# A two-layer decoder on one core: four-part operand stacks, values two steps at a time, and rounding shared by three engines

### What is the reference?

```python
qkv = (x @ qkv_w + qkv_b).reshape(b, t, 3, H, DH)      # H = 16, DH = 16; then softmax(q k) v
...
def act_quant(x):
    scale = 127.0 / jnp.clip(jnp.max(jnp.abs(x), axis=-1, keepdims=True), 1e-05)
    return jnp.clip(jnp.round(x * scale), -128, 127) / scale
def bit_linear(x, w):                                   # w rounded to -1, 0, 1 likewise
    return jnp.einsum('bsd,hd->bsh', xq, wq)
# feed-forward: bit_linear(256 -> 1024), depthwise conv over the rows, silu, act_quant, bit_linear(1024 -> 256)
```

### What was edited?

- The query stack is written as four parts (middle, middle again, low, high), the key stack too (low, middle, high, high again). Only one part is copied, by GpSimd or ScalarE. The loads of a head become two DMAs of 48 rows; in one of them the source repeats the high part.
- The first loads of an attention start for each 48 rows as their parts are there. The cross-attention's keys are loaded pair by pair through the same function, and its queries three pairs ahead of the attention and the rest during it.
- In the own attention the values of two steps are taken together, and the ring of exponentials has 6 places in place of 4 (in all three attentions).
- In the feed-forward TensorE spreads the scales a second time, ScalarE copies them to SBUF, GpSimd scales tiles 1 and 3 and rounds tile 3, ScalarE rounds 0, 2 and 1, VectorE does the rest. The order of the products is 0, 2, 1, 3 to 7.
- The second projections go key, query, key, query by halves, the first of them between the transposes of the feed-forward's rows; the attention behind them no longer waits on entry.
- Filler matmuls: 26 become 14 ahead of the cross-attention, 9 become 2 after the second projections, 12 become 2 between the transposes, 6 + 6 become 4 + 4 + 4 in the feed-forward.
- One 256 x 256 weight (`wide_q`) is loaded in each batch and no longer resident.

```diff
+PROBS = 6
...
-    def value(pair, s):
-        pieces = [("value", pair, s)]
-        if s == len(steps) - 1:
+    def values(pair, s):
+        pieces = [("value", pair, s + n) for n in range(together)]
+        if s + together == len(steps):
...
-            while sum(len(steps[later]) for _, later in held[1:]) >= 2:
-                value(*held.pop(0))
+            while sum(len(steps[later]) for _, later in held[together:]) >= 2:
+                values(*held[0])
+                held = held[together:]
...
+        Q_MIDDLE, Q_MIDDLE_TOO, Q_LOW, Q_HIGH = range(4)
+        K_LOW, K_MIDDLE, K_HIGH, K_HIGH_TOO = range(4)
...
-            entered(pe)
-            busy_tensor(wait, 7)
+            if entered:
+                entered(pe)
+                busy_tensor(wait, 7)
...
-                nc.sync.dma_start(A.q_pair[0:ROWS, slot, h, :], q_cut[r + DH * h:r + DH * (h + 1), :, k, :]) \
-                    .then_inc(*up(LOADED[2 * slot + h], A.tag, pair, by=16))
+                src, dst = q_cut[r + DH * h:r + DH * (h + 1), :, k, :], A.q_pair[:, slot, h, :]
+                if low is not True:
+                    nc.sync.dma_start(dst[0:UPPER, :], spread(src[:, Q_HIGH], 1, 3)).then_inc(*up(LOADED[2 * slot + h], A.tag, pair, by=16))
+                if low is not False:
+                    nc.sync.dma_start(dst[UPPER:ROWS, :], src[:, Q_MIDDLE:Q_LOW + 1]).then_inc(*up(LOADED[2 * slot + h], A.tag, pair, by=16))
...
-        def double_queries(engine, k, *event):
-
-            engine.tensor_copy(q_cut[:, 3:5, k], q_cut[:, 0:2, k])
-            engine.tensor_copy(q_cut[:, 5, k], q_cut[:, 0, k]).then_inc(*up(*event))
...
+        def high_again(cut, n, tag):
+            k, half = divmod(n, 2)
+            nc.gpsimd.tensor_copy(half_of(cut[:, K_HIGH_TOO], k, half), half_of(cut[:, K_HIGH], k, half)).then_inc(*up("part_again", tag, "k", n))
...
-            busy_tensor(6, 0)
-            for mm in range(NH):
-                pe.wait_ge(*at(QUANTISED[by_scalar_rounded(mm)], mm))
+            for i in range(NT):
+                ins = nc.tensor.matmul(flat_banks(0, 2)[:, P * i:P * (i + 1)], widen(q_scale[:, i:i + 1], P), ident[:, :], start=True, stop=True)
+                if i % 4 == 3:
+                    ins.then_inc(*up("rows_spread", "again", i // 4))
+            pe.wait_ge(*at("scales_copied", 1))
+            for mm in HIDDEN_ORDER:
+                pe.wait_ge(*at(QUANTISED[rounder_of(mm)], mm))
...
-                if mm == 0:
-                    busy_tensor(6, 0)
+                if mm in HIDDEN_ORDER[0:3]:
+                    busy_tensor(4, 0)
             busy_tensor(26)
             for j in range(NT // 2):
                 turn_tensor("feed", j)
                 if j == 1:
-                    busy_tensor(12)
+                    second_unit_tensor(0)
+                    busy_tensor(2)
...
+        GPSIMD_SCALED, SCALAR_ROUNDED, GPSIMD_ROUNDED = (1, 3), (0, 2, 1), 3
+        HIDDEN_ORDER = (0, 2, 1, 3, 4, 5, 6, 7)
...
+        def feed_gpsimd():
+            for mm in GPSIMD_SCALED:
+                pool.wait_ge(*at("scales_copied", 1))
+                ins = nc.gpsimd.tensor_tensor(conv[:, mm, :], conv[:, mm, :], absolute[:, 0, :], ALU.mult)
+                if mm == GPSIMD_ROUNDED:
+                    pool_own(ins)
+                    nc.gpsimd.tensor_scalar(hq[:, mm, :], conv[:, mm, :], ROUND, ROUND, ALU.add, ALU.subtract).then_inc(*up(QUANTISED["gpsimd"], mm))
+                else:
+                    ins.then_inc(*up("hidden_scaled_too", mm))
...
+            for half in range(2):
+                act.wait_ge(*at("rows_spread", "again", half))
+                nc.scalar.copy(absolute[:, 0, HALF * half:HALF * (half + 1)], bank(half)).then_inc(*up("scales_copied", half))
+            for mm in SCALAR_ROUNDED:
+                act.wait_ge(*at("hidden_scaled_too" if mm in GPSIMD_SCALED else "hidden_scaled", mm))
...
-            for mm in range(NH):
-                ins = nc.vector.tensor_tensor(conv[:, mm, :], conv[:, mm, :], flat_banks(6, 2), ALU.mult)
-                if by_scalar_rounded(mm):
-                    ins.then_inc(*up("hidden_scaled", mm))
-                else:
-                    own(ins)
-                    nc.vector.tensor_scalar(hq[:, mm, :], conv[:, mm, :], ROUND, ROUND, ALU.add, ALU.subtract).then_inc(*up(QUANTISED[0], mm))
+            for mm in HIDDEN_ORDER:
+                if mm not in GPSIMD_SCALED:
+                    nc.vector.tensor_tensor(conv[:, mm, :], conv[:, mm, :], flat_banks(6, 2), ALU.mult).then_inc(*up("hidden_scaled", mm))
+            for mm in HIDDEN_ORDER:
+                if rounder_of(mm) == "vector":
+                    dve.wait_ge(*at("hidden_scaled", mm))
+                    nc.vector.tensor_scalar(hq[:, mm, :], conv[:, mm, :], ROUND, ROUND, ALU.add, ALU.subtract).then_inc(*up(QUANTISED["vector"], mm))
...
-        second_units = [(name, k, half) for k in range(KD) for name in ("k", "q") for half in range(2)]
+        second_units = [(name, k, half) for k in range(KD) for half in range(2) for name in ("k", "q")]
...
-            busy_tensor(9, 0)
+            busy_tensor(2, 0)
...
-            busy_tensor(26, cross_banks[0])
+            busy_tensor(14, cross_banks[0])
...
-            heads_tensor(second_heads, second_banks_free, 0)
+            heads_tensor(second_heads, None, 0)
```

More of the change, by code:

```diff
@@ L207, in attention_plan @@
             held.append((pair, s))
-            while sum(len(steps[later]) for _, later in held[1:]) >= 2:
-                value(*held.pop(0))
-    for which in held:
-        value(*which)
+            while sum(len(steps[later]) for _, later in held[together:]) >= 2:
+                values(*held[0])
+                held = held[together:]
+    for which in held[::together]:
+        values(*which)
     while late:
@@ L560, in build_program @@
         wide_v = area.take(2, D)
+        wide_q = area.take(KD, D)
         area.at = WIDE_AT
@@ L591, in ring @@
             def ring(self):
-                by, n, had = {}, 0, [None] * 3
+                by, n, had = {}, 0, [("second_rest", 4 + j) if self.tag == "second" else None for j in range(3)]
                 for kind, *key in self.plan:
@@ L616, in build_program @@
                                            (47, ("late", "low", 2)), (51, ("late", "low", 3))] +
-                                          [(n, ("late", "doubles", i)) for i, n in enumerate((37, 41, 54, 58))] +
-                                          [(n, ("fill", 1)) for n in (1, 3, 5, 9, 11, 15, 17, 19, *range(24, 31, 2))]),
+                                          [(n, ("fill", 1)) for n in (1, 3, 5, 9, 11, 15, 17, 19, *range(24, 31, 2))], 2),
                                     Heads("cross", CTX, True, 10, q_more_pairs, context_keys, V_ctx, (), [(n, ("fill", 1 if n < 15 else 10)) for n in range(16)]),
@@ L881, in heads_sync @@
                 minus_ones(a)
-            if a == "second":
-                keys_ready(0)
-                load_keys(A, 0)
+            if a == "own":
                 queries_ready(0)
-                load_queries(A, 0)
-                for pair in (1, 2):
-                    load_keys(A, pair)
-                    load_queries(A, pair)
-            else:
[L892 to L899, removed]
+                for pair in range(A.slots):
+                    load_queries(A, pair)
+                for low in (False, True):
+                    keys_ready(0, low)
+                    load_keys(A, 0, low)
+                for pair in range(1, A.slots):
+                    load_keys(A, pair)
+            else:
+                if a == "cross":
+                    for pair in range(PAIRS_OF_HEADS):
+                        keys_ready(pair // 4)
+                        load_keys(A, pair)
+                else:
+                    for low in (False, True):
+                        keys_ready(0, low)
+                        load_keys(A, 0, low)
+                for low in (False, True):
+                    queries_ready(0, low)
+                    load_queries(A, 0, low)
+                for pair in range(1, SLOTS):
+                    if a == "second":
+                        load_keys(A, pair)
+                    load_queries(A, pair)
             if a == "own":
@@ L908, in heads_sync @@
                         sp.wait_ge(*at("scored", a, A.last_of(pair - A.slots, A.ns - 1)))
+                    if a == "second" and pair == PAIRS_OF_HEADS - 2:
+                        for loaded in range(PAIRS_OF_HEADS - SLOTS, PAIRS_OF_HEADS):
+                            for h in range(2):
+                                sp.wait_ge(*at(LOADED[2 * (loaded % SLOTS) + h], a, loaded))
+                        nc.sync.dma_start(wide_q, io["wide_q"]).then_inc(*up("wide_q_landed", by=16))
                     nc.sync.dma_start(A.q_pair[ROWS:MORE_ROWS, slot].rearrange("p h (i c) -> p (h i) c", c=P), top_rows[0:PARTS * TH, pair % 2, :]) \
```

(112 more changed lines are left out.)

122 lines of the change are left out of this document (49 added, 73 removed).

### Where does the old version spend its time?

How to read it: one execution, slowest core, us unless ns; L and a number is a source line. 1 busy time by engine, 2 the same in 40 slices (tenths; PEclk the granted TensorE clock), 3 DMA queues, 4 the chain that set the end, 5 groups by cost and what they waited for, 6 DMA issues and landing times.

```text
span 3355.1 us, 46975 instructions
## 1 busy us (share of the span) xinstructions
PE 3191.1 (95%) x17720; PEld 1713.3 (51%) x17720; DVE 2323.0 (69%) x4331; ACT 1782.8 (53%) x2551; POOL 634.7 (19%) x1166
## 2 busy tenths in 40 slices
PE   6999889999999989999999998999999999899999
PEld 4444433378644443337864444334786444433477
DVE  7856688556685578856678557885667855788555
ACT  3565546643456555664355555566424655556632
POOL 0322010024132201012403120100340321020033
PEclk9999999999999999999999999999999999999999
DMA  3212011023121202111312020120231202021023
GB/s 138 51 34 39 1 34 34 11 65 114 32 52 26 40 1 38 30 35 53 115 38 43 18 40 1 39 39 25 63 105 42 40 17 39 5 44 30 10 84 96
DMA packets 118101, 147.74 MB, mean 44 GB/s; under 512 B 25384, under 2 KB 75920, under 8 KB 117596
## 3 DMA queue, kind: packets, MB, share of 16 engines
q1 hardware_dynamic: 117876, 144.74, 18.1%
HBM read 74.25 MB, written 4.46 MB: 23 GB/s over the span
## 4 chain that ended last, share of the span: by engine, by line
PE 51%; DVE 8%; ACT 4%; issue 2%; DMA 1%; SPq 1%; POOL 0%; DVEq 0%; ACTq 0%
PE psum L1908 13%; PE psum L708 9%; PE psum L674 8%; PE psum L646 7%; PE psum L1000 4%; DVE small L796 3%; ACT work L756 2%; PE psum L939 1%; PE psum L717 1%; PE psum L500 1%; DMA work<-work 1%; PE psum L481 1%; PE psum L929 1%; SPq L863 1%; PE psum L1734 1%
## 5 line engine op out<-in xcount | busy, mean ns | idle before, releaser
L796 DVE TENSOR_REDUCE small<-psum 128x1 f32<-128x512 f32 (+6 forms) x1856 | 1136.7, 656 | 210.2 <-PE psum L646 175.9
L756 ACT ACTIVATE work<-psum 128x1024 f32<-128x1024 f32 (+5 forms) x1024 | 918.3, 935 | 419.4 <-PE psum L674 317.4
L646 PE MATMUL psum<-work 96*128 96x512 bf16 (+4 forms) x2688 | 655.7, 308 | 32.8 <-DVE small L796 16.2
L1908 PE MATMUL psum<-rounded_work 128*128 128x512 f32 x2592 | 602.0, 394 | 9.9 <-DVE rounded_work L1994 6.5
L674 PE MATMUL psum<-work 99*128 99x512 bf16 (+4 forms) x2048 | 564.2, 358 | 6.9 <-ACT work L756 4.0
L1908 PEld LDWEIGHTS psum<-rounded_work 128*128 128x128 f32 x2592 | 489.9, 190 | 116.0 <-DVE rounded_work L1994 8.3
L708 PE MATMUL psum<-work 128*32 128x512 f32 (+4 forms) x4480 | 532.3, 528 | 1.6 <-ACT work L756 1.4
L646 PEld LDWEIGHTS psum<-work 96*128 96x128 bf16 x2688 | 233.5, 97 | 544.4 <-DVE small L796 332.2
L674 PEld LDWEIGHTS psum<-work 99*128 99x128 bf16 (+1 forms) x2048 | 178.5, 97 | 199.3 <-ACT work L756 63.1
L2009 ACT CAST rounded_work<-work 128x512 fp32r<-128x512 f32 x144 | 89.4, 621 | 344.5 <-DVE work L2050 321.7
L846 POOL CAST small<-small 128x16 bf16<-128x16 f32 x96 | 18.8, 196 | 1156.2 <-DVE small L803 586.8
(11 more groups left out here) (297 smaller groups left out, 3765.2 us busy)
## 6 DMA issues: line engine op xcount, KB each, us to landing
work<-work SPq DMA_DIRECT2D x320, 192.0 KB, 4.3
work<-combine SPq DMA_DIRECT2D x64, 512.0 KB, 4.1
work<-in_w_gate SPq DMA_DIRECT2D x64, 128.0 KB, 3.5
work<-in_w_up SPq DMA_DIRECT2D x64, 128.0 KB, 3.5
work<-in_w_down SPq DMA_DIRECT2D x64, 128.0 KB, 3.8
work<-in_x SPq DMA_DIRECT2D x8, 512.0 KB, 4.9
out<-x SPq DMA_DIRECT2D x8, 512.0 KB, 2.9
work<-work SPq DMA_DIRECT2D x64, 28.9 KB, 2.0
```

The source lines that it names most:

```text
L646: ins = nc.tensor.matmul(dst[:, c * n:(c + 1) * n], A.q_pair[0:ROWS, slot, h, P * i:P * (i + 1)], A.k_of(pair, h)[0:ROWS, s0:s0 + n], star ...
L756: nc.scalar.activation(probs[0:size, n % 4, :, 0:P * many], banks(2 * (n % 2), 2)[0:size, :, 0:P * many], ACT.Exp, scale=DH ** -0.5).then_ ...
L796: nc.vector.tensor_reduce(tops[:, pair % 2, places[0]:places[-1] + 1:step], src, AX.X, ALU.max) \
L1908: ins = nc.tensor.matmul(dst, a_parts[i], b_parts[j], start=start and n == 0, stop=stop and n == 2, skip_group_check=True)
```

### How fast was the old version?

| | before |
|---|---|
| median of 3 runs, us | 3355.86 (3347.55 to 3356.82) |
| the profiled execution's own time, us | 3356.7 |
| its span, us | 3355.1 |
| TensorE matmul busy, us (share) | 3191.1 (95%) |
| VectorE busy, us (share) | 2323.0 (69%) |
| ScalarE busy, us (share) | 1782.8 (53%) |
| GpSimd busy, us (share) | 634.7 (19%) |
| mean granted TensorE clock | 0.996 |

### What was expected?

TensorE, busy 95% of one chain through four batches, was taken as the bound. Per batch 5 + 3 + 2.5 - 1.5 = 9 us, 36 us in all, gave 3320 us (3294 to 3346), 1.1% less.

### Did it help?

Change in run time: -0.49%.

The change takes 3338.79 us (median of 7 runs, 3333.15 to 3341.53) against 3354.39 us for the kernel before (median of 7, 3347.55 to 3356.97): the ratio is 0.9951, with a 95% interval of 0.994 to 0.9962. It is faster by 15.6 us, where 36 were forecast.

The account below looks back on a forecast made before the run.

Parts of the forecast that it names:

- this gives about 5 us a batch: Own attention: taking values two steps at a time turns 64 visits per batch into 32, saving about 5 us (4 to 6).
- Second attention, 3 us: Second attention's entry: one of eight projections moves earlier (1.75 us) and 7 fillers go (1.5 us); 3 us a batch saved.
- Cross-attention, 2 to 3 us: Cross-attention's first score: doubling copies and twelve fillers gone, three pairs loaded ahead instead of six; 2 to 3 us saved.
- Feed-forward, a loss of 1 to 2 us: Feed-forward: ScalarE's third rounded tile, then six products and four fillers, end around 1255.5 instead of 1253.89; 1 to 2 us lost.
- Slower, by a falling clock: Stage entries: fewer fillers and a 3 us gap lower TensorE's clock, and loads slip: about 3370 us; chance of slower 0.04.

### Why was the prediction wrong: one term of four came to nothing?

**The main cause of the outcome.** The kernel became 0.5% faster because TensorE reaches the first scores of two attentions earlier: the cross-attention's entry fell from 23.3 to 20.7 us and the second attention's from 28.4 to 25.8 us in each batch, with the cross-attention itself about 1 us shorter. Part of that is fewer filler matmuls in front of the first score: with 12 and 7 of them put back the two entries were 2.0 and 0.7 us longer, and the time 6.7 us by the ratios. Part is one of eight projections moved into time that fillers had held: put back, the entry was 1.76 us longer where the clock stayed up, and the time 8 us. Against it, the new feed-forward takes 1.5 us a batch more at full clock, and more where the clock falls in it; with the old one the kernel took 3327.98 us, ratio 0.9927 in place of 0.9951. The two timelines show part of the gain of the cross-attention behind its entry: in the second batch its next scores waited 1.29 us for a load and now wait for none. In the third batch the waits for loads did not shrink, and that gain was not tried alone. The row of those scores before, and under it after:

```profile
1115.30 0.24 PE L646 MATMUL psum<-work 96*128 96x154 bf16 x1 [1.29 <-DMA work<-work]
...
1104.55 0.24 PE L650 MATMUL psum<-work 96*128 96x154 bf16 x1
```

**The step that failed: "this gives about 5 us a batch".** The prediction took the values of the own attention two steps at a time as the largest of its terms, 20 us in all. It brought 0.25 us a batch, 1 us in all. With that term at its measured size the sum is about 3339 us, which is what was measured; that it fits so well is partly luck, since about 1 us a batch of the cross-attention was not forecast and a lower clock, told below, took about as much back.

Two things were wrong in it. First, the reason given was that TensorE was saturated, so that less work there is less time. It was saturated: in the stretch it waited 1.1 us of 127, and ScalarE was busy for only 82. But that held for the old order alone, and the new one opened waits for ScalarE. The scores of two steps now follow each other between two long runs of values; each needs an exponential of about 1 us, and by the program a score waits for the exponential two places earlier, whose PSUM banks it writes. In the second batch TensorE's work fell from 125.7 to 121.5 us and its waits for ScalarE rose from 1.1 to 4.7: 2.4 for exponentials and 2.3 for the copy of the gathered sums. That ScalarE is the cause was shown by cutting its work: with half of the exponentials left out, the own attention took 122.7 us with the paired values and 125.4 without, 2.7 us a batch, while with all exponentials the two differ by 0.27 us (126.94 and 127.2). Even so it was 2.7 and not 5. More banks for the scores, or the copy on another engine, were not tried.

Second, the price of a visit was read from a bad row. Four matmuls in 0.61 us beside eight in 1.06 seemed to give 0.16 us of fixed cost. From an earlier start, the timeline before shows the whole run:

```profile
1149.24 1.06 PE L708 MATMUL psum<-work 128*32 128x512 f32 x8
1150.24 0.38 PE L646 MATMUL psum<-work 96*128 96x154 bf16 x3
```

The four had been the tail of these eight, cut off where the stretch shown began. The 0.16 us came out near the truth by luck: TensorE's work did fall by 4.2 us for 32 visits fewer, or 0.13 us each.

**Second attention, 3 us: near, with one link wrong.** Moving one of eight projections ahead was to bring 1.75 us, and 7 fillers fewer 1.5, with the operands there in time. The entry fell by 2.6 us. Put back alone, the projection cost 1.76 us, as forecast; the seven fillers cost only 0.7, because without them the first score waits 0.69 us for a load.

**Cross-attention, 2 to 3 us: right, a little small.** Without VectorE's copies the loads were to come earlier, and twelve fillers in front of them could go. The entry brought 2.7 us, and the attention behind it about 1 us that was not forecast. With the twelve fillers back the first score no longer waits for its load (0.49 us before the change), so the loads do come earlier; which part of the change does that was not tried.

**Feed-forward, a loss of 1 to 2 us: right in size, its last link wrong at full clock.** With GpSimd and ScalarE sharing the scaling and rounding, the forecast let ScalarE's third tile and the four fillers behind its products set the end. In the trace the last five products start when GpSimd has rounded its tile, 0.06 us after it, and that rounding took 4.00 us, 1.7 times a scaling (4.68 us for two). Five tiles' products (4.54 us) still lay behind it, where before three (2.79 us) lay behind the last wait. From the end of the first spread of the scales to the last product it is 15.9 us (1228.76 to 1244.62) where it was 14.4 (1239.51 to 1253.89). VectorE was done early, at 1239.14, and then waited 4.87 us for the products: its relief was no gain.

**Slower, by a falling clock: it fell in one of the places named, and took back some of the gain.** The prediction's strongest way to end slower was that TensorE's granted clock falls where fillers are fewer and behind a gap of about 3 us ahead of the feed-forward's first product. After TensorE's 3.00 us gap ahead of the first product the granted clock was 0.59 in a 4 us stretch of the second batch: it stood at 1.2 GHz for most of it in place of 2.4. In the fourth batch, after the same gap, it stayed at 1.00. The busy time by stretches, second and then fourth batch (columns: stretch, length, busy us of PE, PEld, DVE, ACT, POOL, clock, DMA share, GB/s):

```profile
1233.00:1237.00 4.00, 3.45 (x16) 2.08 (x17) 4.00 (x5) 3.94 (x5) 3.91 (x3) 0.59 0.00 0
```

```profile
2879.00:2883.00 4.00, 2.89 (x21) 2.00 (x22) 4.00 (x5) 3.96 (x4) 3.91 (x3) 1.00 0.00 0
```

The part up to the last product took 76.00 us in the one and 76.03 in the other: GpSimd set the end, and a TensorE at half speed was still ahead of it. It was not so everywhere. In the third batch, where the clock also fell, it took 76.39 us. Over all six traced kernels with the new feed-forward the clock stood at half around the first product in 13 of 24 batches, and with the old one, whose gap there is 0.82 us, in none of eight. Where it stayed down longest, up to 6.8 us, the part took 77.6 us, 1.5 more. There TensorE itself set the end: in the fourth batch of the kernel with the fillers put back, the last five tiles' products start 1.64 us after GpSimd's rounding has ended (2890.46), with no wait.

```profile
2883.00:2890.00 7.00, 6.03 (x23) 3.43 (x24) 6.57 (x7) 6.68 (x7) 6.91 (x3) 0.51 0.00 0
```

```profile
2892.10 4.53 PE L1494 MATMUL psum<-w2q,work 128*128 128x256 bf16 x40
```

At the two entries with fewer fillers the trace of the change shows no fall.

### What carries over to other kernels?

An engine with almost no waits may still depend on a second one that is idle for a third of the time: before work is taken off the first, look at whether each burst that the new order makes still leaves the second, and the buffers between them, time to follow. Work that is given to idle engines helps only if the chain through them is shorter than the one it replaces; here VectorE, ScalarE and GpSimd together took 1.5 us longer than VectorE with ScalarE alone, and the longer gap on TensorE cost clock besides. A merged row at the edge of an asked stretch may be a cut one, so ask again with a wider stretch before its count or duration is used as a price.

### What did the runs show that was not expected?

- GpSimd's rounding of one tile of 128 x 1024 (add and subtract a constant, f32 to bf16) took 4.00 us in each batch, where VectorE's takes 0.69 us and GpSimd's product of two f32 tiles of that size 2.36 us. It ran beside VectorE's four roundings, and of those one took 1.52 us (the median of the four is 0.75). The Trainium skill's page "SBUF — State Buffer", section "Who interferes with whom", says that VectorE's copies and tensor_scalar can enter a mode that uses the port pair shared with GpSimd, and that whoever comes second then waits for the whole instruction. The trace agrees as far as the VectorE rounding of 1.52 us goes, which runs beside GpSimd's; but that one and two more of VectorE's end within GpSimd's 4.00 us, so neither engine shut the other out for the whole of what the trace records. No run here has GpSimd's rounding alone, so how much of the 4.00 us is waiting stays open.
- The mean clock came out lower with the change, though the two profiled executions (0.996 before, 0.997 after) do not show it: 0.994 to 0.998 over its seven runs (median 0.995), against 0.996 to 1.0 over the 23 runs of the kernel before that were made beside the experiments (median 0.998). The five other kernels with the new feed-forward, on the same chips as those 23, had medians of 0.995 to 0.996. Of the 23, the fifteen on one chip show the price: at 0.998 they took 3350.50 to 3353.17 us, at 0.996 they took 3357.57 and 3358.48. By that a clock lower by 0.002 costs some 5 us, an estimate. With the fillers at the two entries back it was no higher (median 0.996). From a gap of the same 3.00 us the clock fell in the second and third batches and not in the fourth.
- The second attention took 212.95 to 213.15 us with the change and 212.4 to 213.0 in the other kernels tried. What moves it by these tenths stays open.
